# Second graph attention as one stream of 53 steps of 15 chunks, each step with a window of destinations of its own

### Which function is being tuned?

```python
h = (x @ W).reshape(n, HEADS, OUT_C)                 # n = 6250, HEADS 4, OUT_C 64
a_src = jnp.einsum('nhc,hc->nh', h, att_src)
a_dst = jnp.einsum('nhc,hc->nh', h, att_dst)
e = a_src[src] + a_dst[dst]                          # edges and one self loop per node
e = jnp.where(e > 0, e, NEG_SLOPE * e)
m = jax.ops.segment_max(e, dst, num_segments=n)
ex = jnp.exp(e - m[dst])
denom = jax.ops.segment_sum(ex, dst, num_segments=n)
alpha = ex / (denom[dst] + 1e-16)
msg = alpha[:, :, None] * h[src]
out = jax.ops.segment_sum(msg, dst, num_segments=n)
return jax.nn.relu(out.reshape(n, HEADS * OUT_C) + bias)
```

### What was edited?

The edge list is cut without regard to tiles: 52 whole steps of 15 chunks (two groups of 8 and 7) and one rest step of 2 chunks, which runs first. Each step sums into a window of 128 destinations that begins at its own lowest destination; where a step's destinations reach beyond 128 nodes, it is run through again with the next window (`n > 1`). A window's sums leave PSUM by ScalarE (`part`) and are shifted by two matmuls with 0/1 matrices (`moves`) into the two tiles that it may touch, one PSUM bank for each (`pMove`); VectorE adds each to sums `NUM` of all tiles, held in SBUF. `NUM` is filled by the projection stage and multiplied by the self loops' weights ahead of the first step. A tile is finished (`settle`, the same eight operations as before) after the window behind which no later step reaches it. All edge indices are loaded in the projection stage; the gather buffer has two rings, and weighted rows go to a buffer `M` of their own. The search for each tile's granules in the first projection stage, with VectorE operations over 98x1563 elements, gives way to a smaller one over 53x60 elements. The destination terms go to DRAM once and come back per window (`cur`). The core of the diff:

```diff
-CHUNKS = (6, 6, 5)
-OFFS = (0, 6, 12)
+CHUNKS = (8, 7)
+OFFS = (0, 8)
 ALL = sum(CHUNKS)
+SE = ALL * P
+WHOLE = EDGES // SE
+REST = -(-(EDGES - WHOLE * SE) // P)
+STEPS = WHOLE + 1
+PAD = WHOLE * SE + REST * P - EDGES
 DEPTH = 4
-SE = sum(CHUNKS) * P
+RINGS = 2
 GRAN = 32
 NGRAN = EDGES // GRAN
...
+            K.NUM = middle.enter_context(nc.sbuf_tensor("g_sums", [P, TILES + 1, DIM + 8], F32))
+            K.ESRC = middle.enter_context(nc.sbuf_tensor("g_edge_src", [P, STEPS + RINGS, ALL], I32))
+            K.EDST = middle.enter_context(nc.sbuf_tensor("g_edge_dst", [P, STEPS, ALL], F32))
+            project(K, "b0", "combine", gat_weights=(L1_gnn_W, L1_gnn_att_src, L1_gnn_att_dst))
...
+        ch.mark(V.tensor_reduce(cols[:, 0:1], self.low[:, :], AX.X, ALU.min))
+        ch.link(V.tensor_reduce(top[:, :], self.high[:, :], AX.X, ALU.max))
+        ch.link(V.tensor_scalar(cmp[:, 1:TILES], K.iota[0:STEPS, 1:TILES], float(P), cols[:, 0:1], ALU.mult, ALU.is_le))
+        ch.link(V.tensor_reduce(cols[:, 2:3], cmp[:, 1:TILES], AX.X, ALU.add))
+        ch.mark(V.scalar_tensor_tensor(cols[:, 3:4], cols[:, 2:3], -float(P), cols[:, 0:1], ALU.mult, ALU.add))
+        ch.link(V.tensor_tensor(top[:, :], top[:, :], cols[:, 0:1], ALU.subtract))
+        ch.link(V.tensor_scalar(cmp[:, :], K.iota[0:STEPS, 0:TILES], float(P), top[:, 0:1], ALU.mult, ALU.is_le))
+        ch.link(V.tensor_reduce(cols[:, 1:2], cmp[:, :], AX.X, ALU.add))
...
                 if pre == "combine":
                     load_results(sp, 0)
                     load_results(sp, 1)
+                    for to, start in ((K.ESRC, K.SRCP), (K.EDST, K.DSTP)):
+                        sp.dma_start(to[:, 1:STEPS, :], start[0:WHOLE * SE].rearrange("(s p c) -> p s c", p=P, c=ALL)).then_inc(K.edges_in, 16)
+                        sp.dma_start(to[:, 0, 0:REST], start[WHOLE * SE:EDGES + PAD].rearrange("(p c) -> p c", p=P)).then_inc(K.edges_in, 16)
...
+        G = sb("G", [P, RINGS, ALL, DIM + 4])
+        M = [sb(f"M{j}", [P, CHUNKS[j], DIM + 4]) for j in J]
+        OH, OT = [[raw[:, OFFS[j] * P:(OFFS[j] + CHUNKS[j]) * P].rearrange("p (c n) -> p c n", n=P) for j in J] for raw in (K.rawA, K.rawL)]
...
+                sp.wait_ge(adm_ready, 1)
+                sp.dma_start(K.ADM[0:TILES * P, :].rearrange("(t p) k -> p t k", p=P), adm[:, :, :]).then_inc(adm_out, 16)
+                sp.wait_ge(adm_out, 16)
...
+                        sp.wait_ge(cur_used, w + 1)
                         sp.sem_inc(passed, 1)
-                        sp.dma_start(edge_src[:, bass.ds(slot, 1), :].rearrange("p o c -> p (o c)"),
-                                     K.SRCP[bass.ds(e0, SE)].rearrange("(p c) -> p c", p=P)).then_inc(src_in, 16)
-                        sp.wait_ge(onehots[NJ - 1], s + 1)
+                        sp.dma_start(cur[:, bass.ds(slot, 1), :].rearrange("p o k -> p (o k)"), K.ADM[bass.ds(r0, P), :]).then_inc(cur_in, 16)
...
+                def gather(s, b, j, now):
+                    landed(gp, s - 1, j)
+                    if not isinstance(s, int):
+                        gp.sem_inc(passed, 1)
+                    for c in range(OFFS[j], OFFS[j] + (CHUNKS[j] if not isinstance(s, int) or s > 0 else REST if j == 0 else 0)):
+                        gp.indirect_dma_start(G[:, b, c, :], None, K.T1, bass.IndirectOffsetOnAxis(ap=now[:, c:c + 1], axis=0)).then_inc(gathered[j], 16)
+                def step(s, b):
+                    used = field(gp, s - (RINGS - 1) if isinstance(s, int) else gp.snap(s - (RINGS - 1)), 1, 1, STEPS * TILES)
+                    gp.wait_ge(sources_kept, s - (RINGS - 1))
+                    gp.sem_inc(passed, 1)
                     for j in J:
-                        gp.wait_ge(src_kept[j], s + (1 + (DEPTH if j == NJ - 1 else 0)))
-                        freed(gp, agg_done[j], s)
+                        gp.wait_ge(msg_ready, gp.snap(used * NJ + j))
                         gp.sem_inc(passed, 1)
-                        for c in range(CHUNKS[j]):
-                            gp.indirect_dma_start(G[j][:, c, :], None, K.T1,
-                                                  bass.IndirectOffsetOnAxis(ap=idx[j][:, c:c + 1], axis=0)).then_inc(gathered[j], 16)
+                        gather(s, b, j, source[:, b, :])
+                gp.wait_ge(K.edges_in, 64)
+                for s in range(RINGS):
+                    for j in J:
+                        gather(s, s, j, K.ESRC[:, s, :])
+                with gp.Fori(1, STEPS // RINGS) as i:
+                    for b in range(RINGS):
+                        step(gp.snap(i * RINGS + b), b)
+                for s in range(STEPS // RINGS * RINGS, STEPS):
+                    step(s, s % RINGS)
...
+                def add_part(w, t, half):
+                    v.wait_ge(moved, w * 2 + half)
+                    added_before(v, w, half)
+                    v.sem_inc(passed, 1)
+                    to = K.NUM[:, bass.ds(v.snap(t + half), 1), 0:DIM + 4].rearrange("p o d -> p (o d)")
+                    V.tensor_tensor(to, to, pMove[half][:, 0:DIM + 4], ALU.add).then_inc(added, 1)
+                def window(s, w, again, t):
+                    ch = Chain(v, chain, w * WINDOW)
+                    ids = K.iota[:, 0:P]
+                    if again:
+                        ch.link(V.tensor_scalar(TI, TI, float(P), None, ALU.add))
+                    else:
+                        at = K.BASE[:, s:s + 1] if isinstance(s, int) else K.BASE[:, bass.ds(s, 1)]
+                        ch.link(V.tensor_scalar(TI, ids, at, None, ALU.add))
+                    one_hots(s, w, 0)
+                    one_hots(s, w, 1)
+                    scores(ch, s, w, 0)
+                    weigh(s, w, 0)
+                    for half in range(0 if t is None else 2):
+                        add_part(w, t, half)
+                    at = K.SHIFT[:, s:s + 1] if isinstance(s, int) else K.SHIFT[:, bass.ds(s, 1)]
+                    V.tensor_scalar(moves[:, :], K.iota[:, 0:2 * P], at, None, ALU.is_equal).then_inc(moves_made, 1)
+                    scores(ch, s, w, 1)
+                    if not again:
+                        keep_sources(s)
+                    weigh(s, w, 1)
+                    assert ch.n == WINDOW
...
+                def settle_tiles(s, w):
+                    t0, t1 = field(v, s, 4, 0, TILES), field(v, s, 5, 0, TILES)
+                    with v.If(t1 > t0):
+                        added_before(v, w, 2)
+                        v.sem_inc(passed, 1)
+                        with v.Fori(t0, t1) as t:
+                            settle(t)
...
+                    ch.mark(V.memset(G[:, 0, REST:ALL, :], 0.0))
+                    ch.mark(V.memset(K.NUM[:, TILES, :], 0.0))
...
+                    own = K.NUM[:, 0:TILES, 0:DIM].rearrange("p t (h k) -> p t h k", h=HEADS)
+                    ch.mark(V.tensor_tensor(own, own, exs[:, :, :].rearrange("p t (h o) -> p t h o", o=1).to_broadcast([P, TILES, HEADS, CH]), ALU.mult))
+                    ch.mark(V.tensor_copy(K.NUM[:, 0:TILES, DIM:DIM + 4], exs[:, :, :]))
...
+                def step(s):
+                    n, w0 = windows(v, s)
+                    if isinstance(s, int) and s == 0:
+                        window(s, 0, False, None)
+                    else:
+                        previous = s - 1 if isinstance(s, int) else v.snap(s - 1)
+                        window(s, w0, False, field(v, previous, 2, 0, TILES - 1))
+                        settle_tiles(previous, w0)
                     with v.If(n > 1):
+                        last = field(v, s, 2, 0, TILES - 1)
                         with v.Fori(1, n) as g:
-                            s = v.snap(s0 + g)
-                            cs = Chain(v, chain, (t + 1) * START + t * END + s * STEP)
-                            first_group(cs, s)
-                            absorb(s)
-                            other_groups(cs, s)
-                            assert cs.n == STEP
-                v.sem_inc(own_used, DEPTH)
-                v.sem_inc(onehots[NJ - 1], DEPTH)
+                            t = nc.s_assert_within(v.snap(last - n + g), 0, TILES - 1, skip_runtime_bounds_check_because=
+                                                   "a window begins in a tile at or under that of its step's last window")
+                            window(s, v.snap(w0 + g), True, t)
...
+                total = all_windows(act)
+                with act.Fori(0, total) as w:
+                    keep_turned(w, 0)
+                    keep_turned(w, 1)
+                    exps(w, 0)
+                    exps(w, 1)
+                    freed(act, agg_done[NJ - 1], w + 1)
+                    nc.scalar.activation(part[:, :], pAgg[:, 0:DIM + 4], ACT.Copy).then_inc(part_kept, 1)
...
+                def move(w, half):
+                    if half == 0:
+                        pe.wait_ge(part_kept, w)
+                        pe.wait_ge(moves_made, w)
+                        added_before(pe, w, half)
```

(149 more changed lines are left out.)

301 lines of the change are left out of this document (119 added, 182 removed).

### What did one profiled run look like?

The page is one execution under the profiler, slowest core; times in us unless marked ns, Lnnn a source line. Parts: engine busy times, 40 slices in busy tenths (PEclk is TensorE's granted clock), DMA queues, the critical chain, the costliest instruction groups (busy, mean ns, idle before and its releaser), DMA issues. The chain is left out here.

```text
span 2717.9 us, 56933 instructions
## 1 busy us (share of the span) xinstructions
PE 2068.1 (76%) x13200; PEld 1847.4 (68%) x13201; DVE 1666.5 (61%) x4625; ACT 968.3 (36%) x2742; POOL 1520.8 (56%) x1476
## 2 busy tenths in 40 slices
PE   4423218988476888788888888888849999999997
PEld 3323218988355666666666666666749999999996
DVE  4566525655584666666566656666766766676664
ACT  2323216766241111111111111111226665665663
POOL 2167753434105777777777777777124555565554
PEclk8766659999697788888787878787659999999998
DMA  7312233333353444444444444443722332323332
GB/s 191 86 49 80 79 106 114 114 91 106 122 190 106 111 111 114 114 113 113 112 111 112 111 111 112 111 112 104 213 89 42 69 70 49 68 63 74 68 47 34
DMA packets 193933, 271.38 MB, mean 100 GB/s; under 512 B 73898, under 2 KB 147477, under 8 KB 193745
## 3 DMA queue, kind: packets, MB, share of 16 engines
q0 software_dynamic: 83248, 203.73, 28.9%
q1 hardware_dynamic: 109865, 66.28, 9.0%
q10 hardware_dynamic: 776, 0.89, 0.1%
HBM read 202.82 MB, written 69.72 MB: 100 GB/s over the span
## 5 line engine op out<-in xcount | busy, mean ns | idle before, releaser
L2070 POOL DMA_INDIRECT at_G<-h_as,at_idx x850 | 808.2, 951 | 391.0 <-issue 263.5
L2274 PE MATMUL at_pAgg<-at_G,at_OH 128*128 128x260 f32 x1700 | 550.9, 493 | 133.1 <-DVE at_ACC L2122 91.2
L2274 PEld LDWEIGHTS at_pAgg<-at_G,at_OH 128*128 128x128 f32 x1700 | 414.7, 251 | 234.3 <-DVE at_G L2104 148.5
L1731 ACT ACTIVATE e_full<-e_pH,g_bias_hidden 128x256 f32<-128x256 f32 x640 | 325.4, 508 | 120.1 <-PE e_pH L1614 92.2
L2214 ACT ACTIVATE at_OT<-at_pTr 128x384 f32<-128x384 f32 (+1 forms) x300 | 125.7, 470 | 671.3 <-PE at_pTr L2259 671.0
L1492 POOL DMA_INDIRECT out_dram<-e_ob,e_to x108 | 182.6, 1691 | 252.2 <-DVE e_ob L1888 111.2
L1612 PE MATMUL e_pH<-e_xT_high,e_WA_high 128*128 128x256 f32 x1072 | 309.4, 289 | 2.9 <-DVE e_WA_low L1807 2.9
L2104 DVE TENSOR_TENSOR at_G<-at_G,at_pIds 128x1536 f32<-128x1536 f32 x150 | 249.8, 1666 | 86.5 <-ACT at_pIds L2221 86.5
L1614 PE MATMUL e_pH<-e_xT_high,e_WA_low 128*128 128x256 f32 x1072 | 302.4, 282 | 0.0
L1613 PE MATMUL e_pH<-e_xT_low,e_WA_high 128*128 128x256 f32 x1072 | 302.0, 282 | 0.0
L1732 ACT ACTIVATE e_hT_high<-e_pH,g_bias_hidden 128x256 fp32r<-128x256 f32 x536 | 278.5, 520 | 0.0
(11 more groups left out here) (357 smaller groups left out, 4017.3 us busy)
## 6 DMA issues: line engine op xcount, KB each, us to landing
e_xs<-slot_rows SPq DMA_DIRECT2D x54, 257.0 KB
at_G<-h_as,at_idx POOLq DMA_INDIRECT x850, 2.8
b_rows<-expert_out SPq DMA_DIRECT2D x14, 896.0 KB, 6.8
g_raw_first<-in_L_ffn_W_dram POOLq DMA_DIRECT2D x8, 1024.0 KB, 7.9
g_raw_last<-in_L_ffn_W_dram POOLq DMA_DIRECT2D x8, 1024.0 KB
gate_rows<-b_Y SPq DMA_DIRECT2D x7, 924.0 KB, 4.2
xt_ar<-a_og SPq DMA_DIRECT2D x7, 910.0 KB, 4.4
h_as<-b_og SPq DMA_DIRECT2D x7, 910.0 KB, 4.2
```

What stands on the lines that cost most here:

```text
L1731: nc.scalar.activation(full[n][:, :], pH[n][:, 0:MT], func, bias=at)
L2070: gp.indirect_dma_start(G[j][:, c, :], None, K.T1, bass.IndirectOffsetOnAxis(ap=idx[j][:, c:c + 1], axis=0)).then_inc(gathered[j], 16)
L2274: last = nc.tensor.matmul(pAgg[:, 0:DIM + 4], OH[j][:, c, :], G[j][:, c, :], start=(j == 0 and c == 0), stop=(j == NJ - 1 and c == CHUNKS[ ...
```

### How long did it take before?

| | before |
|---|---|
| time, median of 3 runs | 2728.64 us (2725.32 to 2729.83) |
| profiled execution, own time | 2719.49 us |
| profiled execution, span from first to last instruction | 2717.9 us |
| mean granted TensorE clock | 0.839 |
| PE / DVE / POOL / ACT busy | 76% / 61% / 56% / 36% |
| first and last gather of the second attention begin | 833.7 us, 1908.5 us |

### Did it help?

Change in run time: +6.0%.

| | before | changed |
|---|---|---|
| median time | 2725.19 us (8 runs) | 2885.7 us (2881.51 to 2890.63, 8 runs) |
| ratio | 1 | 1.0598, 95% interval 1.0574 to 1.0622 |
| span of the profiled execution | 2717.9 us | 2886.5 us |
| mean granted TensorE clock | 0.839 | 0.789 |

The changed kernel is 6% slower, 160 us, where 2690 us, about 35 us less, was forecast. The spans differ by 168.6 us. Outside the second attention almost nothing moved: from the first load of the gating's weights to the end it is 796.8 us before (from 1921.1 us) and 797.2 after (from 2089.3 us).

What follows compares the result with a forecast made beforehand. GpSimd's gathers set the pace before, VectorE's chain likely after. The stage ends 47 us earlier, edge loading costs about 10, the smaller search returns about 6: about 40 us less, 2690 us predicted, range 2645 to 2745.

Steps and rivals of the forecast that it cites:

- VectorE's step, forecast at 19.2 to 19.4 us: Second attention: VectorE's work per step falls from 20.6 us to this; 52 such steps take about 1000 us.
- The gathers bound the kernel before: GpSimd's 850 gathers, one each 1.25 us, set the pace; the change leaves 782, 979 us, 85 us less.
- VectorE's chain would become the longer one: In a changed step VectorE's 19.2 to 19.4 us exceed the 18.8 us of 15 gathers.
- VectorE's step gains "register loads": VectorE's step also gains register loads, listed without a size of their own.
- The gains and losses with a number: VectorE's step loses 1.2, 1.2 and 0.8 us, gains about 1.1 for addition and shift matrices, and a longer wait.
- VectorE's wait for the destination terms would grow from 2.85 to about 3.6 us: VectorE's wait for TensorE and ScalarE in a step grows with 15 chunks turned ahead of the scores.
- VectorE would start later: Multiplying 49 tiles by self loops' weights takes 14 us, so first one-hots come at about 853 us, not 837.
- Loading all edges in the projection costs 10 us, the smaller search gives back 6: Projection: some 13300 more packets ahead of its third load cost about 10 us; smaller search returns about 6.
- The strongest way to a slower kernel: VectorE's waits at branches, semaphores and shifts make all 52 steps 20.8 us, about 2765 us total; slower had chance 0.24.

### Why was the prediction wrong?

The prediction was 2690 us, a gain of about 35 us; the kernel took 2885.7 us. The main cause is the control flow at the end of a step. Three register loads and the branches around them, which nothing covers, leave VectorE idle for 3.13 us in a step, and behind the idle stretch that this gives TensorE the clock is low just where VectorE waits for TensorE's destination terms, 5.69 us. With two of the three loads and one branch taken out the kernel took 2695.85 us, 190 us less. In the sum the failed term is VectorE's step, forecast at 19.2 to 19.4 us and measured at 23.09 us: over 52 intervals (23.09 - 19.3) x 52 is 197 us, about the size of the miss.

Point by point:

- *The gathers bound the kernel before, and 782 of them would take 979 us.* The number and the 946 ns of one held. That VectorE's chain would become the longer one held too: GpSimd now idles in every step.
- *VectorE's step gains "register loads", put at next to nothing.* The gains and losses with a number (20.6 less 3.2, plus 1.1 and 0.75) already make 19.25 us, so the loads have at most 0.15 us in the 19.2 to 19.4 us, and no row of the kernel before was given for them. This is the term that failed first. The kernel before also loads registers and branches at the end of a step, but there VectorE's sequencer does it under a last weighting of 1.49 us, and only 0.64 us is seen:

```profile
1415.45 1.49 DVE L2104 TENSOR_TENSOR at_G<-at_G,at_pIds 128x1280 f32<-128x1280 f32 x1 [0.36 <-ACT at_pIds L2221]
...
1417.58 0.30 DVE L2167 TENSOR_SCALAR at_pIds<-at_pIds 128x128 f32<-128x128 f32 x1 [0.64 <-issue]
```

  In the changed kernel the end of a step is a finished tile, eight short operations each waiting for the one before, and the loads and branches behind it are covered by nothing: 3.13 us are seen. With the branch for a second window and its two register loads taken out, which no step of these data needs (the sums' 1590 instructions are 30 for each of 53 windows), the gap was 1.34 us and the kernel took 2695.85 us, 190 us less. With the branch and loads kept and only the never entered body made small, it took 2887.42 us. The records of VectorE's sequencer show the load as the dear part, the branch as the cheap one:

```profile
L2019 DVEq FUSED_REGOPS  x475: 57/190/197, 854.8 to 2081.2; - x159
L2019 DVEq TENSOR_LOAD <-g_edge_steps x267: 298/303/324, 854.4 to 2080.9; - x134
```

```profile
L2237 DVEq COMPARE_BRANCH  x53: 56/72/74, 868.0 to 2076.9; - x53
```

  A load is 0.30 us, but it comes with a register operation of 0.19 us, a shorter one and a check, and in the changed kernel's trace the start of one load lies 0.73 us behind the start of the one before (1422.38, 1423.10 and 1423.84 us in one step). The compare and branch is 0.07 us, and 0.21 us pass from its start to the next instruction. Two loads and a branch are thus 1.67 us of the 1.79 us; the jump back at the loop's end was also 0.13 us quicker without them. The Trainium skill, page "Advanced Engine Details and Errata", section "Control Flow Timing", has a compare-and-branch at about 108 ns; the trace has 72 ns in the record and 0.21 us with the jump. The Trainium skill, page "Runtime: NRT & Kernel Launch", section "Instruction fetch mechanics", has a register load at about 200 ns, from HBM; here, from SBUF, the load alone is 303 ns. That section of the Trainium skill also says that a taken branch out of the fetched pages forces a fetch; with the body behind the branch made small nothing changed, so no such fetch shows here.
- *VectorE's wait for the destination terms would grow from 2.85 to about 3.6 us.* It grew to 5.69 us. The 2.85 us was a quick step; over all steps of the kernel before the wait was 3.49 us. The larger part of the miss is that the forecast left out TensorE's clock. TensorE idles 4.19 us ahead of the turns, and from just behind the first turns it runs at a granted clock of 0.50 for 13 us, through the destination terms. With 15 products of the identity put into the idle stretch the wait was 3.51 us in one step, 3.9 us in the mean (205.7 us in 53 waits), and the kernel took 2774.56 us, 111 us less. With the destination terms at full clock the forecast 3.6 us was about right. The Trainium skill, page "TensorE: Matmul & The Clock Gate", Part 1, describes two states of the clock, 1.2 and 2.4 GHz, set by how busy the engine has been; the rows agree on the two states, 0.50 and 1.00, but with the 15 products the clock also fell to 0.50 after 13 us in which TensorE was busy for 12.6 us.
- *The two terms are one chain.* They don't add: taking out two loads and the branch (1.79 us of gap) also took the destination terms out of the slow stretch (most of 1.86 us more), 3.65 us in all. The step was then 19.44 us, next to the forecast 19.2 to 19.4, and the time 2695.85 us next to the forecast 2690. That closeness is in part luck: the gap was still 1.34 us where the forecast has about 0.8, and the wait 4.0 us in the mean where it has 3.6, so its other terms were together about 0.8 us too large.
- *VectorE would start later, first one-hots at 853 us, 14 us of it for the self loops' weights.* Measured 856.1 us and 13.23 us.
- *Loading all edges in the projection costs 10 us, the smaller search gives back 6.* VectorE's first operation of the attention came at 832.04 instead of 827.25 us, 4.8 us later, against 4 forecast, but by luck, as neither part held. The search belongs to the first projection stage, and TensorE's first instruction for the experts behind it came at 407.2 instead of 405.4 us, so nothing was gained by then; from there to the second attention 3.0 us more were lost and not 10.
- *The strongest way to a slower kernel, a step of 20.8 us by waits at branches, semaphores and shifts, 2765 us,* named the right place but sized it too small: it didn't see the clock, 2.16 us a step.

That finishing a tile at the end of a step was to blame was tried too. With the finishing in the middle the gap was 0.94 us, but its own two loads then cost 1.40 us, the second group's sums came later, so that the next one-hots waited 3.67 us for them, and gathered rows came 3.04 us late: 2881.35 us.

### What carries over to other kernels?

Count the register loads, compares and loops of an engine that sets the pace, and ask behind which operation they stand: here the finishing's two loads cost nothing behind a 2.02 us operation and 1.40 us behind a short one, and behind a chain of short ones each load was 0.73 us in the path. Where TensorE then idles for some microseconds in every round, look at its clock row by row, and at which work lies in the slow stretch. Taking out the two loads and the branch gave back both the gap and the slow wait, 190 us; filling TensorE's idle stretch with work that ended in time gave back the wait alone, 111 us. A branch that data never take still costs its loads.

### What did the runs show of the hardware?

- With TensorE idle for 4.1 us out of 23.7 the granted clock stayed at 1.00 through the idle stretch, fell to 0.50 in the second microsecond of the next work, and was at 0.95 again only 13 us of unbroken work later. With the stretch filled by 15 products it stayed at 1.00 for 13 us in which TensorE was busy for 12.6 us, fell all the same, and was at 0.95 again 7 us later.
- Work added to TensorE (15 products of the identity in each of 53 steps, one core) made the kernel 3.9% faster (2885.7 to 2774.56 us); 26 products instead of 15, 2.5 us more, took 98 of these 111 us back.
- A register load from SBUF held VectorE's sequencer for 0.73 us with the register operations that belong to it, of which the load's own record is 0.30 us; a compare and branch held it for 0.21 us.
- The length of a program passed over by a branch in each of 52 rounds cost nothing that can be seen (2887.42 against 2885.7 us).
